# A shared PSUM bank changes the order of two users: the projection of the convolved input ahead of the gate input's first half

## The diff under test

In the order of the bank, PROJ and Z0 change places. On ScalarE the copy of the projection moves from half step 23 to 22, that of the gate input from 20 to 23. On TensorE the first half of the gate input moves from slot 8 to slot 9, right behind the projection. The code is the same for the first front and for the front in every chunk. No arithmetic changes.

```diff
-        GCN, GT_, YT0, YT1, T_H, U0, U1, OUT, Z0, PROJ, DT0, DOT, DT1, MX, C_ROWS, Z1 = range(16)
+        GCN, GT_, YT0, YT1, T_H, U0, U1, OUT, PROJ, Z0, DT0, DOT, DT1, MX, C_ROWS, Z1 = range(16)
...
                 if u == 19:
                     take_u(f, q, 1)
                     silus(f, q)
-                if u == 20:
+                if u == 22:
+                    take_proj(f)
+                if u == 23:
                     take_z(f, q, 0)
-                if u == 23:
-                    take_proj(f)
                 if u == 25:
                     softplus(f, q, 0)
...
                 if n in (5, 6):
                     convolved(f, n - 5)
-                if n == 8:
-                    gate_input(f, 0)
                 if n == 9:
                     project_u(f, q)
+                    gate_input(f, 0)
                 if n in (10, 11):
                     step_logits(f, n - 10)
```

## The program it belongs to

```python
h = relu(adj @ x @ gcn_w + gcn_b);  h = layernorm(h) * ln_g + ln_b
xz = h @ w_in;  xc, z = xz[:, :256], xz[:, 256:]
u = silu(causal_conv4(xc) + conv_b)
dbc = u @ w_xp                                   # 8 step columns, 16 of B, 16 of C
dt = softplus(dbc[:, :8] @ w_dt + b_dt)
hst = exp(dt * A) * hst + dt * B * u             # for each node, 256 channels x 16 states
y = (hst @ C + u * D_skip) * silu(z);  x = x + y @ w_out
```

## Baseline

| | before |
|---|---|
| median of 3 runs | 1417.75 us (1417.06 to 1418.38) |
| profiled execution | 1418.05 us, span 1415.9 us |
| TensorE matmul busy | 1091.7 us (77%) |
| VectorE busy | 1070.4 us (76%) |
| ScalarE busy | 790.5 us (56%) |
| GpSimd busy | 627.7 us (44%) |
| scans, 320 on VectorE | 391.6 us, idle ahead of them 75.1 us |
| decays, 320 on ScalarE | 217.9 us, idle ahead of them 102.1 us |
| GpSimd ahead of the step size, 640 to 1130 us | idle 26.0 us in 8 waits, for the softplus |

### One profiled run, no edit

The page is one execution under the profiler, slowest core; times in us unless marked ns, Lnnn a source line. Parts: engine busy times, 40 slices in busy tenths (PEclk is TensorE's granted clock), DMA queues, the critical chain, the costliest instruction groups (busy, mean ns, idle before and its releaser), DMA issues. The chain is left out here.

```text
span 1415.9 us, 21485 instructions
## 1 busy us (share of the span) xinstructions
PE 1091.7 (77%) x7014; PEld 727.3 (51%) x7064; DVE 1070.4 (76%) x1469; ACT 790.5 (56%) x1396; POOL 627.7 (44%) x373
## 2 busy tenths in 40 slices
PE   0367766766767298999999999999978672599995
PEld 0134433433434143555666666665655472488884
DVE  5688988888898622999989989898998983733333
ACT  3755555555455345767777677776766732433333
POOL 4010111111011104988988889898988950000000
PEclk9989899889998799999999999999998776699998
DMA  8389988888987225344352634335133203255551
GB/s 252 136 320 334 328 317 316 309 319 306 362 315 279 97 75 177 100 173 133 113 169 66 201 103 153 129 112 169 55 119 106 75 15 144 72 165 164 165 163 36
DMA packets 66243, 252.84 MB, mean 179 GB/s; under 512 B 8328, under 2 KB 9104, under 8 KB 53200
## 3 DMA queue, kind: packets, MB, share of 16 engines
q1 hardware_dynamic: 48896, 220.55, 46.4%
q10 hardware_dynamic: 17280, 31.46, 5.8%
HBM read 219.88 MB, written 32.11 MB: 178 GB/s over the span
## 5 line engine op out<-in xcount | busy, mean ns | idle before, releaser
L1315 DVE TENSOR_TENSOR_SCAN agg<-ps,state_fast,bx_fast 128x512 f32<-128x512 f32 x320 | 391.6, 1266 | 75.1 <-ACT ps L1247 38.2
L1021 POOL TENSOR_TENSOR bx_fast<-dtu_fast,bbc_fast 128x1024 f32<-128x1024 f32 x160 | 373.7, 2364 | 25.0 <-DVE agg L1315 12.3
L262 ACT ACTIVATE sign_out<-adj 128x2048 bf16<-128x2048 uint32 x100 | 191.0, 1910 | 151.9 <-DVE bits L286 151.6
L1247 ACT ACTIVATE ps<-dts_fast,decay_fast 128x512 f32<-128x512 f32 x320 | 217.9, 686 | 102.1 <-DVE agg L1315 95.1
L295 DVE TENSOR_TENSOR masked<-bits,ps 128x1024 bf16<-128x1024 fp8e4 x200 | 235.6, 1217 | 25.6 <-DVE bits L286 21.5
L333 PE MATMUL ps<-h_halves,masked 128*128 128x257 f16 x1600 | 232.0, 292 | 11.0 <-DVE masked L295 10.2
L1493 PE MATMUL ps<-bits_fast,h_halves 128*128 128x512 fp8e4 x800 | 194.3, 385 | 24.6 <-DVE h_halves L164 24.1
L321 PE MATMUL ps<-y_block,yt 16*128 16x512 bf16 x400 | 82.8, 419 | 165.9 <-DVE masked L295 91.4
L644 PE MATMUL ps<-h_halves,bits_l 128*128 128x257 f16 x1600 | 178.7, 275 | 33.8 <-DVE h_halves L535 33.8
L333 PEld LDWEIGHTS ps<-h_halves,masked 128*128 128x128 bf16 x1600 | 148.3, 103 | 86.8 <-issue 42.5
L644 PEld LDWEIGHTS ps<-h_halves,bits_l 128*128 128x128 fp8e4 x1600 | 156.8, 98 | 55.7 <-DVE h_halves L535 34.1
(11 more groups left out here) (263 smaller groups left out, 1188.8 us busy)
## 6 DMA issues: line engine op xcount, KB each, us to landing
adj<-in_adj SPq DMA_DIRECT2D x100, 1024.0 KB, 6.1
bbc_fast<-b_rows SPq DMA_DIRECT2D x80, 512.0 KB, 4.4
adj_compact<-bits ACTq DMA_DIRECT2D x100, 256.0 KB, 5.5
bits_fast<-adj_compact SPq DMA_DIRECT2D x40, 640.0 KB, 4.5
bits_l<-adj_compact SPq DMA_DIRECT2D x40, 640.0 KB, 4.0
cbc_fast<-b_rows SPq DMA_DIRECT2D x40, 256.0 KB, 4.7
x_cur<-in_x SPq DMA_DIRECT2D x1, 2560.0 KB, 9.3
h_block<-in_L_gnn_h SPq DMA_DIRECT2D x10, 256.0 KB, 5.9
```

Source lines behind the costliest of these rows:

```text
L262: act.activation(junk[:, k % 2, :], adj[:, k % RING, :].bitcast(U32), ACT.Sign, accum_out=m.nz[:, bass.ds(ib * NCH + k, 1)]).then_inc(coun ...
L1021: pool.tensor_tensor(bx[:, n % LAG, :, :], dtu[:, :, :], bbc[:, n // 2 % 4, n % 2, :].unsqueeze(1).to_broadcast([P, 2, W]), ALU.mult).then ...
L1247: act.activation(da[u % 3], dts[:, q, h, :], ACT.Exp, scale=decay[:, h * ST + n:h * ST + n + 1]).then_inc(a_ready, 1)
L1315: dve.tensor_tensor_scan(hs[:, n % LAG, h, :], da[u % 3], bx[:, n % LAG, h, :], state[:, u:u + 1], ALU.mult, ALU.add).then_inc(scan_done, 1)
```

## On the chip

Change in run time: +0.45%.

With the change the kernel takes 1423.64 us (median of 7 runs, 1421.31 to 1427.74) against 1418.10 us (median of 7, 1417.06 to 1419.29): a ratio of 1.0045, 95% interval 1.0031 to 1.0059. It is slower, by about 5.5 us between the medians.

The account below looks back on a forecast made before the run. TensorE's queue and ScalarE's softplus were taken to set each chunk's round; 9 x 0.7 = 6.3 us, less some 0.2 us absorbed in each, left about 4.5 us slower: 1422.0 us, range 1416 to 1427.5.

Parts of the forecast that it names:

- The main cause, TensorE's wait between two users of one bank: After every projection TensorE waits for its copy, 0.59 us and a hand-over, about 0.7 us, delaying everything behind it.
- The freed scan gives nothing back: VectorE's scan no longer waits 0.60 us, not subtracted because VectorE waits longer again before the round closes.
- the wait of 1.18 us: At the round's end, VectorE's next scan waits 1.18 us for the decay behind the softplus; taken as slack.
- The strongest way to the other side: VectorE's scans set the round: 0.60 us back nine times, 5.4 us, 1412.3 us; faster by over 0.2% had chance 0.18.
- The sum: Nine chunks carry a next front: 9 x 0.7 = 6.3 us, about 4.5 us left after absorption.
- the absorption: Waits of TensorE further on take up some 0.2 us of each chunk's loss, an estimate.
- The first front is even: The first front, ahead of the chunks, neither gains nor loses time.
- Storing the B rows earlier changes nothing: The earlier store of the B rows has no effect, as none of the round's waits is for them.

Follow-up runs that it names:

- ScalarE's other order: Changed kernel with ScalarE's copy of the projection behind the decay of half step 23 instead of 22: 1422.88 us, ratio to before 1.0026.
- the other three kernels: Changed kernel, aggregation between projection and gate input: 1417.15 us; kernel before, both adjacent in old order: 1423.09 us; kernel before, gate input's copy one half step later: 1416.72 us.

## Afterwards

### Why the prediction was right

**The main cause, TensorE's wait between two users of one bank: right.** The kernel became slower, by 5.5 us between the medians, mainly because TensorE now waits 0.72 us in every chunk for ScalarE to copy out the bank that the projection and the gate input share. In the kernel before, an addition (L1470) and some aggregation (L1493) stood between the gate input, which started at 831.72 us, and the projection, which started at 834.23, and the bank was copied out under them:

```profile
832.61 0.59 PE L1493 MATMUL ps<-bits_fast,h_halves 128*128 128x512 fp8e4 x2
...
833.26 1.04 PE L1470 MATMUL ps<-ident,ps_fast 128*128 128x128 f32 x8
```

The change puts the two side by side in TensorE's queue. In the changed trace TensorE then sits idle 0.72 us in every chunk until the projection's copy (0.59 us) has released the bank, and the round, from one chunk's step size to the next one's, grows from 61.43 to 62.20 us. With four aggregation products put back between the two and all else left as changed, the wait is gone in all fronts but the last, the round is 61.32 us and the kernel takes 1417.15 us against 1418.67 us before. With the old order kept and the cover taken away, the wait is 0.69 us and the time 1423.09 us. With the cover still missing and ScalarE's copy of the projection one decay later, which leaves ScalarE a wait of 1.00 us in place of 1.95, the time stays at 1422.88 us. So the loss is the uncovered hand-over, not the order of the two on either engine. The Trainium skill, "Perfetto Trace Analysis", section "Matmuls", advises that independent groups of matmuls should rotate through different PSUM banks, so that ScalarE's or VectorE's emptying of one overlaps the next group. These runs agree: with work for another bank in between, the hand-over cost nothing, and without it 0.7 us.

**The freed scan gives nothing back: right but for a little.** The forecast left out the 0.60 us that a scan no longer waits, since VectorE and GpSimd wait for the softplus at the end of the round anyway. With the gate input's copy in the kernel before put behind one more decay, which takes that wait out, the time was 1416.72 us against 1418.67 us, and the round 61.31 us against 61.42: 0.11 us of 0.60 came back, and GpSimd's wait for the softplus rose from 2.89 to 3.50 us. VectorE's freed time did not go into the wait of 1.18 us that the forecast pointed at, which is the same in both, but into one ahead of a product with C, where by the code it waits for TensorE's broadcast of a C row (the trace names no engine, only "remote"). Before, and with the scan's wait taken out:

```profile
846.95 1.22 DVE L1323 TENSOR_TENSOR ps_fast<-agg,ps 128x1024 f32<-128x1024 f32 x1 [1.07 <-remote]
```

```profile
847.11 1.22 DVE L1323 TENSOR_TENSOR ps_fast<-agg,ps 128x1024 f32<-128x1024 f32 x1 [1.67 <-remote]
```

The strongest way to the other side, 5.4 us faster because the scans set the round, is excluded by the round's length, and the interval of that run's gain, 0.7 to 4.5 us, leaves it out too.

**The sum: near, in part by luck.** The forecast was 0.7 us in nine chunks less 0.2 us absorbed in each, 4.5 us; the medians differ by 5.5 us. What was mis-sized is the absorption. In one chunk, before and after, TensorE's additions ahead of the place of the change (L1470) and the two logits (L1439):

```profile
829.97 1.91 PE L1470 MATMUL ps<-ident,ps_fast 128*128 128x128 f32 x16
...
838.12 1.12 PE L1439 MATMUL ps<-bc_fast,w_dt_fast 8*128 8x512 f32 x2
...
844.60 1.12 PE L1439 MATMUL ps<-bc_fast,w_dt_fast 8*128 8x512 f32 x2
```

```profile
832.92 1.91 PE L1470 MATMUL ps<-ident,ps_fast 128*128 128x128 f32 x16
...
841.96 1.12 PE L1439 MATMUL ps<-bc_fast,w_dt_fast 8*128 8x512 f32 x2
...
848.33 1.12 PE L1439 MATMUL ps<-bc_fast,w_dt_fast 8*128 8x512 f32 x2
```

From the additions to the first logits TensorE lost 0.89 us, not 0.7 (9.04 against 8.15): the wait of 0.72, about 0.1 because the gate input itself took 1.16 us instead of 1.06, and 0.07 by which the projection had overlapped the work behind it. From the first logits to the second it gained 0.11 us (6.37 against 6.48), not 0.2. Before, it waited 0.34 us there for the first softplus, which ran late behind the delayed scan; taking the scan's wait out of the kernel before gives the same 6.37 us. So what the forecast took as absorbed and what the freed scan gives back are the same 0.11 us here, and 0.78 us are left in that chunk.

Nor were there nine such chunks: the starts of the step size grew apart by 0.24 and 0.55 us in the first two rounds, by 0.76 to 0.78 in the next six, and came together by 0.73 us in the last, where no aggregation fills TensorE and its clock differed. Together 0.24 + 0.55 + 4.60 - 0.73 = 4.66 us in the profiled pair. That this lies so near the forecast's 4.5 us is luck: the last round's gain, which was not in the sum, made up for the smaller absorption. A further 0.63 us of the profiled pair were lost ahead of the first step size, in work that the change does not touch: the first front itself took no longer.

**The first front is even: right.** The first front, made ahead of the scan chunks, took 23.04 us before and 22.98 us after from its first convolution to its step size. There TensorE had waited 2.44 us for the gate input's copy ahead of the projection; now it waits 1.51 us there, for the convolved input, and then 0.73 us for the bank behind the projection.

**Storing the B rows earlier changes nothing: held.** The rows of B are stored once the projection's copy is done. That copy comes earlier with respect to the scans, 5.31 us behind TensorE's additions where it came 6.20 us behind them. But the lengthened waits in the changed trace are GpSimd's for ScalarE's softplus (2.89 to 4.40 us) and VectorE's ahead of the product with C (1.07 to 1.96 us), neither for the rows of B. With the four aggregation products put back the copy comes just as early, and the time is that of before within 0.3%.

### What to carry to other kernels

When several results take turns in one PSUM bank, two neighbours in TensorE's queue paid the copy of the first in full here (about 0.7 us), whichever came first; what stands between them in program order, for another bank, is the cover. Look in the trace for the work between the two users before moving one, and count a removed wait as a gain only if its engine does not wait longer again before the round closes. The distance between the starts of one instruction from chunk to chunk shows such a change well: in the steady chunks of one trace it varied by 0.05 us, where the total time varies by some microseconds from run to run.

### What was not expected of the hardware

The last front became shorter, from 65.35 to 64.62 us between its step sizes, and there the granted clock differs. Windows around the second logits of that front, first before, then after (stretch, length, busy time and count of PE, PEld, DVE, ACT, POOL, granted clock, DMA share, GB/s):

```profile
1093.00:1096.00 3.00, 2.95 (x5) 0.60 (x4) 0.01 (x1) 0.56 (x1) 0.00 (x0) 0.50 0.01 2
```

```profile
1099.00:1102.00 3.00, 2.02 (x6) 0.63 (x4) 0.95 (x1) 1.27 (x3) 0.00 (x0) 0.87 0.05 17
```

And the logits themselves in the two timelines:

```profile
1093.34 2.07 PE L1439 MATMUL ps<-bc_fast,w_dt_fast 8*128 8x512 f32 x2
```

```profile
1099.41 1.28 PE L1439 MATMUL ps<-bc_fast,w_dt_fast 8*128 8x512 f32 x2
```

In both kernels TensorE had stood idle 2.14 us for the softplus a few us earlier, and the granted clock was 0.50 behind that, the lower of its two levels (1.2 of 2.4 GHz), before from 1086 to 1096 us and after from 1093 to 1099 us. After the change it was back at the upper level in most of the 3 us that hold the logits, before it was not, and the pair of products took 1.28 us against 2.07. With ScalarE's other order they took 1.12 us and that last round 64.39 us; in the other three kernels they took 2.07 us and the round 65.18 to 65.35 us, also with the old order and no cover. So the shorter last round goes with the earlier higher clock, and it gave back a part of what the eight rounds ahead had lost. Why the higher clock was granted sooner in two of the kernels no run here shows.
